# Last stage of a one-core network: two buffers for the values, gate product in place, copies ahead of weight loads, other orders

### What is the reference?

```python
def attn_layer(x, Wqkv, qs, ksc, Wo):
    qkv = x @ Wqkv
    q, k, v = jnp.split(qkv, 3, -1)
    ...
    q = l2norm(q) * qs
    k = l2norm(k) * ksc
    q = q * cos * scale + rotate_half(q) * sin * scale
    k = k * cos * inv + rotate_half(k) * sin * inv
    out = local_attention(q, k, v)
    return out.transpose(0, 2, 1, 3).reshape(b, n, INNER) @ Wo

def ffn_layer(x, g, bln, W1, b1, W2, b2):
    mu = x.mean(-1, keepdims=True)
    var = ((x - mu) ** 2).mean(-1, keepdims=True)
    xn = (x - mu) / jnp.sqrt(var + 1e-05) * g + bln
    a, gate = jnp.split(xn @ W1 + b1, 2, -1)
    return a * jax.nn.gelu(gate, approximate=False) @ W2 + b2

for i in range(DEPTH):
    x = attn_layer(shift_tokens(x), ...) + x
    x = ffn_layer(shift_tokens(x), ...) + x
```

### What does the change do?

`v2` gets two buffers, and the signal of the copies becomes two, one for each. `fn` goes from two buffers to one. `hh` is gone: the gate product is written over `gg`. On SP the value copies of a step are issued first and the weight loads behind them, and `load_w1`/`load_w2` come one step earlier. The orders of the calls on PE, ACT, DVE and POOL are laid out anew. The work itself is the same.

```diff
-        v2 = self.sb("v2", [P, TILES, 2, PAIRS * HD])
+        v2 = self.sb("v2", [P, 2, TILES, 2, PAIRS * HD])
-        fn = self.sb("fn", [P, 2, 2 * SEQ])
+        fn = self.sb("fn", [P, 2 * SEQ])
-        hh = self.sb("hh", [P, 3, 2 * SEQ])
...
         def sp(k):
             s = nc.sync
             l = k // NSEQ
-            if k >= 0 and k % NSEQ == 6 and l + 1 < DEPTH:
-                if l:
-                    s.wait_ge(*z_out.at(last(l - 1) // 2))
-                    s.wait_ge(*rot_in.at(l))
-                load_small(l + 1)
-                load_scales(l + 1, s)
-            for l in range(DEPTH - 1):
-                if k == last(l) + 2:
-                    s.wait_ge(*w_mm.at(last(l)))
-                    load_wo(l + 1)
-                if k == last(l) + 4:
-                    s.wait_ge(*a_mm.at(last(l) // 2, 2))
-                    load_w1(l + 1)
-                    s.wait_ge(*f_mm.at(last(l) // 2))
-                    load_w2(l + 1)
             if 0 <= k < N:
...
-                            s.dma_start(to, v2[w * WIN:(w + 1) * WIN, 0:e, half, :]).then_inc(v_put.sem, 16)
+                            s.dma_start(to, v2[w * WIN:(w + 1) * WIN, k % 2, 0:e, half, :]).then_inc(v_put[k % 2].sem, 16)
+            if k >= 0 and k % NSEQ == 6 and l + 1 < DEPTH:
...
             for l in range(DEPTH - 1):
                 if k == last(l) - 1:
...
+                if k == last(l) + 2:
+                    s.wait_ge(*w_mm.at(last(l)))
+                    load_wo(l + 1)
+                if k == last(l) + 3:
+                    s.wait_ge(*a_mm.at(last(l) // 2, 2))
+                    load_w1(l + 1)
+                    s.wait_ge(*f_mm.at(last(l) // 2))
+                    load_w2(l + 1)
...
@@ values, PE @@
-                    p.wait_ge(*v_put.all(u))
+                    p.wait_ge(*v_put[u % 2].all(u // 2))
...
@@ value, ACT @@
-                if u:
-                    a.wait_ge(*v_put.all(u - 1))
-                a.activation(v2[:, int(x[1]), "ab".index(x[2]), :], PS[:, j % 3, :], ACT.Copy).then_inc(v_out.sem)
+                if u >= 2:
+                    a.wait_ge(*v_put[u % 2].all(u // 2 - 1))
+                a.activation(v2[:, u % 2, int(x[1]), "ab".index(x[2]), :], PS[:, j % 3, :], ACT.Copy).then_inc(v_out.sem)
...
@@ affine, ACT @@
-                if u >= 4:
-                    a.wait_ge(*a_mm.at(u // 2 - 2, 2))
+                if u >= 2:
+                    a.wait_ge(*a_mm.at(u // 2 - 1, 2))
...
@@ gelu, ACT @@
-                    a.wait_ge(*h_in.at(i - 1, c))
+                    a.wait_ge(*f_mm.at(i - 1))
...
@@ order of ACT, second half of a turn @@
             centred(2 * i + 1)
             squared(2 * i + 4, "k0b")
+            root(2 * i + 1)
             value(2 * i + 4, "v0a")
-            root(2 * i + 1)
             length(2 * i + 4, "k0")
...
@@ gated, DVE @@
-                if i:
-                    v.wait_ge(*f_mm.at(i - 1))
-                v.scalar_tensor_tensor(hh[0:m, c, :], PS[0:m, FB[c], :], b1[0:m, u // NSEQ % 2, 0, c:c + 1], gg[0:m, c, :], ALU.add, ALU.mult).then_inc(h_in.sem)
+                v.scalar_tensor_tensor(gg[0:m, c, :], PS[0:m, FB[c], :], b1[0:m, u // NSEQ % 2, 0, c:c + 1], gg[0:m, c, :], ALU.add, ALU.mult).then_inc(h_in.sem)
...
@@ order of PE, second half of a turn @@
             centre(2 * i + 1)
             project(2 * i + 4, "v0a")
+            variance(2 * i + 1)
             turn_qk(2 * i + 3, 1, 1)
-            variance(2 * i + 1)
             scores(2 * i + 3, 0)
             turn_p(2 * i + 2, 0)
...
@@ order of POOL, end of a turn @@
             sine(2 * i + 4, "q0")
+            cosine(2 * i + 4, "q0")
             sine(2 * i + 4, "k0")
-            cosine(2 * i + 4, "q0")
+            add(2 * i + 4, "q0")
             cosine(2 * i + 4, "k0")
-            add(2 * i + 4, "q0")
+            sine(2 * i + 4, "q1")
             add(2 * i + 4, "k0")
-            sine(2 * i + 4, "q1")
```

More of the change, by code:

```diff
@@ L2147, in L3f @@
         got_qk = self.signals("got_qa:16", "got_qb:16", "got_ka:16", "got_kb:16")
-        proj, sqr_in, ss_in, ss_max, ss_ln, ss_rs, normed, v_out, v_put = self.signals(
-            "proj:12", "sqr_in:8", "ss_in:8", "ss_max:4", "ss_ln:4", "ss_rs:4", "normed:8", "v_out:4", f"v_put:{16 * 4 * NW}")
+        proj, sqr_in, ss_in, ss_max, ss_ln, ss_rs, normed, v_out, *v_put = self.signals(
+            "proj:12", "sqr_in:8", "ss_in:8", "ss_max:4", "ss_ln:4", "ss_rs:4", "normed:8", "v_out:4", f"v_put0:{16 * 4 * NW}", f"v_put1:{16 * 4 * NW}")
         sined, cosined, rotated = self.signals("sined:4", "cosined:4", "rotated:4")
@@ L2219, in begin @@
             load_scales(0, a)
-            lmask = hh[:, 0, 0:TILES * 2 * KEYS].rearrange("p (t b k) -> p t b k", t=TILES, b=2)
+            lmask = gg[:, 0, 0:TILES * 2 * KEYS].rearrange("p (t b k) -> p t b k", t=TILES, b=2)
             nc.sync.dma_start(lmask, d["c_local"]).then_inc(got_m.sem, 16)
@@ L2239, in settled @@
             v.wait_ge(*got_m.at(0, 15))
-            v.tensor_copy(lmaskb[:, :, :, :], hh[:, 0, 0:TILES * 2 * KEYS].rearrange("p (t b k) -> p t b k", t=TILES, b=2))
+            v.tensor_copy(lmaskb[:, :, :, :], gg[:, 0, 0:TILES * 2 * KEYS].rearrange("p (t b k) -> p t b k", t=TILES, b=2))
         def sp(k):
@@ L2270, in sp @@
                             to = vw[half * HD + part:half * HD + part + WIN, k % 2, w + shift:w + shift + NW * (e - 1) + 1:NW, :]
-                            s.dma_start(to, v2[w * WIN:(w + 1) * WIN, 0:e, half, :]).then_inc(v_put.sem, 16)
+                            s.dma_start(to, v2[w * WIN:(w + 1) * WIN, k % 2, 0:e, half, :]).then_inc(v_put[k % 2].sem, 16)
+            if k >= 0 and k % NSEQ == 6 and l + 1 < DEPTH:
+                if l:
+                    s.wait_ge(*z_out.at(last(l - 1) // 2))
+                    s.wait_ge(*rot_in.at(l))
+                load_small(l + 1)
+                load_scales(l + 1, s)
             for l in range(DEPTH - 1):
@@ L2402, in ffn_gate @@
                     p.wait_ge(*qk_in.at(min(u + 2, N - 1), 7))
-                p.matmul(PS[0:m, FB[c], :], w1[:, DI + o:DI + o + m], fn[:, i % 2, :], start=True, stop=True).then_inc(g_mm.sem)
+                p.matmul(PS[0:m, FB[c], :], w1[:, DI + o:DI + o + m], fn[:, :], start=True, stop=True).then_inc(g_mm.sem)
             def ffn_up(u, c):
@@ L2409, in ffn_up @@
                 p.wait_ge(*g_in.at(i, c))
-                p.matmul(PS[0:m, FB[c], :], w1[:, o:o + m], fn[:, i % 2, :], start=True, stop=True).then_inc(a_mm.sem)
+                p.matmul(PS[0:m, FB[c], :], w1[:, o:o + m], fn[:, :], start=True, stop=True).then_inc(a_mm.sem)
             def ffn_out(u):
@@ L2418, in ffn_out @@
                 for c, (o, m) in enumerate(CHK):
-                    mm = p.matmul(PS[:, 6, :], w2[0:m, c, :], hh[0:m, c, :], start=(c == 0), stop=(c == 2))
+                    mm = p.matmul(PS[:, 6, :], w2[0:m, c, :], gg[0:m, c, :], start=(c == 0), stop=(c == 2))
                 mm.then_inc(f_mm.sem)
@@ L2438, in pe @@
             project_out(2 * i)
+            turn_qk(2 * i + 2, 0, 1)
             project(2 * i + 3, "k0b")
-            turn_qk(2 * i + 2, 0, 1)
+            centre(2 * i)
+            project(2 * i + 3, "v0a")
+            turn_qk(2 * i + 2, 0, 2)
             turn_back(2 * i - 1, range(FINAL - 1))
@@ L2443, in pe @@
             turn_back(2 * i - 1, range(FINAL - 1, FINAL))
-            turn_qk(2 * i + 2, 0, 2)
-            centre(2 * i)
-            project(2 * i + 3, "v0a")
             turn_qk(2 * i + 2, 0, 3)
@@ L2453, in pe @@
             turn_qk(2 * i + 2, 1, 1)
+            turn_p(2 * i + 1, 0)
             scores(2 * i + 2, 0)
             turn_qk(2 * i + 2, 1, 2)
-            turn_p(2 * i + 1, 0)
             project(2 * i + 3, "k1a")
             turn_qk(2 * i + 2, 1, 3)
+            values(2 * i + 1, 0)
             project(2 * i + 3, "k1b")
+            turn_qk(2 * i + 3, 0, 0)
             project(2 * i + 3, "v1a")
-            values(2 * i + 1, 0)
-            turn_qk(2 * i + 3, 0, 0)
+            turn_p(2 * i + 1, 1)
+            turn_qk(2 * i + 3, 0, 1)
             scores(2 * i + 2, 1)
-            turn_qk(2 * i + 3, 0, 1)
-            turn_p(2 * i + 1, 1)
             project(2 * i + 3, "v1b")
@@ L2470, in pe @@
             values(2 * i + 1, 1)
+            turn_qk(2 * i + 3, 0, 3)
             project(2 * i + 4, "k0a")
-            turn_qk(2 * i + 3, 0, 3)
             project_out(2 * i + 1)
@@ L2486, in pe @@
             values(2 * i + 2, 0)
+            project(2 * i + 4, "k1a")
             turn_qk(2 * i + 3, 1, 3)
-            project(2 * i + 4, "k1a")
+            turn_p(2 * i + 2, 1)
             scores(2 * i + 3, 1)
-            turn_p(2 * i + 2, 1)
             project(2 * i + 4, "k1b")
             project(2 * i + 4, "v1a")
+            values(2 * i + 2, 1)
             ffn_gate(2 * i + 1, 0)
-            values(2 * i + 2, 1)
             ffn_gate(2 * i + 1, 1)
+            project(2 * i + 4, "v1b")
             ffn_gate(2 * i + 1, 2)
```

(87 more changed lines are left out.)

### What did one profiled run look like?

How to read it: one execution, slowest core, us unless ns; L and a number is a source line. 1 busy time by engine, 2 the same in 40 slices (tenths; PEclk the granted TensorE clock), 3 DMA queues, 4 the chain that set the end, 5 groups by cost and what they waited for, 6 DMA issues and landing times.

```text
span 5433.7 us, 115961 instructions
## 1 busy us (share of the span) xinstructions
PE 4849.3 (89%) x45088; PEld 3299.1 (61%) x45088; DVE 3563.5 (66%) x5067; ACT 3519.6 (65%) x6774; POOL 3631.6 (67%) x2257
## 2 busy tenths in 40 slices
PE   6997978886888699998999899989999899989998
PEld 4664767775444366665666566656666666656665
DVE  3553556664999666666666666666666677666665
ACT  2443744443777477776777777767777677767775
POOL 1111312212999788887888788878888788878883
PEclk9998989998999899999999999999999999999999
DMA  0000000001333222222222222232222222222221
GB/s 21 2 2 6 2 12 1 1 1 40 156 156 149 60 60 54 51 71 58 55 60 71 53 60 52 53 75 51 59 59 67 57 61 54 59 70 49 56 59 46
DMA packets 163478, 288.99 MB, mean 53 GB/s; under 512 B 44143, under 2 KB 60278, under 8 KB 158838
## 3 DMA queue, kind: packets, MB, share of 16 engines
q1 hardware_dynamic: 161926, 281.18, 19.7%
q10 hardware_dynamic: 1008, 0.39, 0.0%
HBM read 90.09 MB, written 2.62 MB: 17 GB/s over the span
## 4 chain that ended last, share of the span: by engine, by line
PE 48%; SPq 10%; DMA 2%; issue 2%; ACT 2%; POOL 1%; DVE 1%; ACTq 0%; DVEq 0%; POOLq 0%
PE ps L2306 16%; SPq L2271 9%; PE ps L2364 7%; PE ps L2319 5%; PE ps L2338 5%; PE ps L2351 4%; PE ps L2377 3%; PE ps L2403 2%; DMA L3f_vw<-L3f_v 2%; PE ps L2410 2%; PE ps L2419 2%; PE ps L2333 1%; POOL L3f_t L2896 1%; POOL L3f_raw L2913 1%; SPq L2176 0%
## 5 line engine op out<-in xcount | busy, mean ns | idle before, releaser
L2896 POOL TENSOR_TENSOR L3f_t<-L3f_raw,L3f_rot 128x512 f32<-128x512 f32 x768 | 1141.2, 1508 | 609.4 <-DVE L3f_raw L2721 609.1
L2306 PE MATMUL ps<-L3f_wqkv,all_z 128*128 128x512 f32 x2304 | 1186.3, 622 | 22.9 <-DVE L3f_raw L2721 13.6
L2905 POOL TENSOR_TENSOR L3f_raw<-L3f_raw,L3f_rot 128x1024 f32<-128x1024 f32 x384 | 909.0, 2372 | 3.8
L2913 POOL TENSOR_TENSOR L3f_raw<-L3f_raw,L3f_t 128x1024 f32<-128x1024 f32 x384 | 906.8, 2367 | 3.8
L2704 DVE TENSOR_REDUCE L3f_ss<-L3f_sqr 128x8 f32<-128x512 f32 x768 | 508.9, 677 | 303.9 <-ACT L3f_sqr L2518 296.0
L2721 DVE TENSOR_TENSOR L3f_raw<-ps,L3f_ri 128x512 f32<-128x512 f32 x768 | 508.1, 683 | 294.0 <-ACT L3f_ri L2528 227.7
L2319 PEld LDWEIGHTS ps<-all_ident,L3f_raw 128*128 128x128 f32 x3072 | 380.4, 145 | 342.9 <-issue 308.3
L2306 PEld LDWEIGHTS ps<-L3f_wqkv,all_z 128*128 128x128 f32 x2304 | 416.6, 200 | 263.8 <-issue 203.8
L2518 ACT ACTIVATE L3f_sqr<-ps 128x512 f32<-128x512 f32 x768 | 444.7, 600 | 164.8 <-PE ps L2306 159.9
L2549 ACT ACTIVATE L3f_qz<-ps 64x512 f32<-64x512 f32 x768 | 451.0, 587 | 135.1 <-PE ps L2319 130.3
L2570 ACT ACTIVATE L3f_pT<-ps 64x512 f32<-64x512 f32 x768 | 454.6, 592 | 122.0 <-PE ps L2351 114.1
(11 more groups left out here) (341 smaller groups left out, 9201.9 us busy)
## 6 DMA issues: line engine op xcount, KB each, us to landing
L3f_vw<-L3f_v SPq DMA_DIRECT2D x1344, 128.0 KB, 2.4
L3a_Bs<-L3a_rows SPq DMA_DIRECT2D x16, 2048.0 KB, 7.1
L3a_Cs<-L3a_rows SPq DMA_DIRECT2D x16, 2048.0 KB, 11.7
L3f_vw<-L3f_v SPq DMA_DIRECT2D x192, 64.0 KB, 2.1
L3f_wqkv<-in_L_ffn_Wqkv SPq DMA_DIRECT2D x24, 256.0 KB, 2.9
L3f_wqkv<-in_L_ffn_Wqkv SPq DMA_DIRECT2D x6, 512.0 KB, 3.9
L3f_wo<-in_L_ffn_Wo SPq DMA_DIRECT2D x48, 64.0 KB, 2.3
out<-all_x SPq DMA_DIRECT2D x8, 256.0 KB, 3.7
```

Source lines behind the costliest of these rows:

```text
L2306: p.matmul(PS[:, j % 3, :], Z[:, u % NSEQ, t * P:t * P + P], w, start=True, stop=True).then_inc(proj.sem)
L2896: op = g.tensor_tensor(t[:, :, to], r[:, :, fr], w[:, 1, to].unsqueeze(1).broadcast_to((P, H, WIN)), ALU.mult)
L2905: g.tensor_tensor(r, r, w[:, 0, :].unsqueeze(1).broadcast_to((P, H, HD)), ALU.mult).then_inc(cosined.sem)
L2913: g.tensor_tensor(r, r, t, ALU.add).then_inc(rotated.sem)
```

### How fast was the old version?

| | |
|---|---|
| time, median of 3 runs | 5427.0 us (5415.25 to 5428.8) |
| the profiled execution, its time / its span | 5435.08 us / 5433.7 us |
| PE busy / PE weight load | 4849.3 us (89%) / 3299.1 us (61%) |
| DVE / ACT / POOL busy | 3563.5 (66%) / 3519.6 (65%) / 3631.6 us (67%) |
| chain that ended last, by engine | PE 48%, SP's queue 10%, DMA 2% |
| value copies `vw<-v` | 1344 of 128 KB and 192 of 64 KB |

### Did it help?

The kernel now needs 5.8% less time.

The changed kernel takes 5107.17 us (median of 4, 5106.65 to 5108.11), the one before 5426.52 us (median of 4, 5415.25 to 5428.8): ratio 0.9416, 95% interval 0.9399 to 0.9432, 319 us less. The profiled execution took 5108.11 us with a span of 5106.7 us.

The account below looks back on a forecast made before the run. PE was taken to bound each pair of the last stage, with one hole: 4.9 us of hole plus 2.1 us of half clock, times 48, is 336 us, a floor near 5091 us; with 29 us allowed, 5120 us, range 5065 to 5215.

Parts of the forecast that it names:

- The main cause: Last stage, each pair: ACT's value activation waits for copies reading the only v2; two v2 remove chain and hole, about 4.9 us.
- What bounds the kernel: Last stage: PE bounds the pair, busy 68.97 of 73 us, with one hole in it.
- the floor of about 66.9 us: Last stage: a pair takes 66.9 us once the hole and the half clock behind it are gone.
- The sum: Last stage: 4.9 us of hole and about 2.1 us at half clock, 7.0 us a pair, times 48, 336 us gained.
- The copies ahead of the weight loads: SP's queue: value copies issued before the eight weight loads make the long holes go, the longest seen 13.9 us.
- The allowance of 0.6 us for each pair: Last stage: 29 us kept back for POOL's rotations that feed turn_qk and small waits opened by the new orders.
- POOL is at 91%: Last stage: POOL's 60.85 us of work become 91% of a 66.9 us pair.
- the likeliest case of 5120: Whole kernel: floor near 5091 us with the allowance of 29 us gives 5120 us.
- The feared opposite: PE waits 7.6 us for one half's rotation on POOL in each pair: 5456 us; chance of slower 0.04.
- The orders: New call orders on the engines: may open small waits, covered by 0.6 us for each pair; no gain given for them.

### Why was the prediction right, and where it was not?

**The main cause.** The gain is the second buffer of `v2`, the tile into which ACT evicts the values and from which SP copies them. With all buffers changed and no order touched the kernel took 5107.43 us, the full change took 5107.17; with in place and single `fn` but one `v2` it took 5425.19, as before. With the changed kernel's two buffers kept and only the wait of a single one put back it took 5403.2. Before, ACT's value activation could overwrite the only `v2` only after SP had issued sixteen copies of the sequence before (10.5 us) and the last had landed (2.1 us). SP in turn began them only when the value matmuls two sequences back had freed `vw`. So once in each pair a chain of waits closed: value matmuls, copies, activation, `root` and `normal` (the layer norm's last steps on ACT and DVE, in order behind the activation), and the transposes of the probabilities, which write the PSUM banks that `normal` reads. PE stood still for 4.8 us in the mean. In the two kernels that differ in that buffer alone, 231.4 us of PE's wait go with it and 87 us of PE's busy time.

**What bounds the kernel, said to be PE with one hole in each pair: right.** After the change PE is busy for all of 600 us windows at clock 1.00, and a pair is 67.07 us against the floor of about 66.9 us that was forecast.

**The sum, 4.9 us of hole and 2.1 us of half clock in each of 48 pairs, 336 us: right in kind, a little large.** Measured over the stage they are 231.4 / 48 = 4.8 and 87 / 48 = 1.8 us, together 318.6 us, 17 less than the sum. That this is also what the median moved by, 319 us, is in part luck: the two profiled executions are 308.9 us apart, as PE waits some 10 us more at other places once the wait is gone. The half clock was seen before the change: a granted clock of 0.50, 1.2 GHz, in the 3 us behind a hole, where eight transposes took 1.94 us that take 1.02 us at the full clock. The Trainium skill, TensorE: Matmul & The Clock Gate, section "HAM oscillation — how this bites in real kernels", tells of a kernel whose waits for DMAs put TensorE back to half rate in every tile, and that it stays at full rate where they are hidden. The traces agree: the mean granted clock in the stage went from 0.96 to 0.99 when the wait went.

**The copies ahead of the weight loads, said to remove the long holes of up to 14 us at the changes of layer: this step failed in its cause.** The long holes are gone, and the second buffer is enough for that. With the old place of the loads in SP's queue put back the changed kernel took 5109.4 us, and the kernel with two `v2` and every old order, loads first as well, took 5107.43. The loads only made the copies later, and lateness hurt only while somebody waited for them. While somebody does, the place seems to count: with the wait of a single buffer, the copies first and the new orders, the longest hole of this kind was 6.0 us in place of 14.1; what part of that is the loads' was not taken apart.

**The allowance of 0.6 us for each pair, 29 us, for waits in POOL's loop and small new ones: nearly all of it too much.** POOL is at 91% as forecast, but in the whole stage PE's matmuls wait 3.2 us for its rotations, against 6.8 before; their waits for the norm on DVE rose from 13.6 to 20.4 us. The time, 5107 us, came 13 us under the likeliest case of 5120: the sum was 17 us too large and the allowance nearly 29, and the two errors work against each other, so a part of that closeness is luck. The feared opposite, a wait of one rotation of 7.6 us in each pair, did not show: no matmul waits from 3000 to 4140 us.

**The orders, of which nothing but small new waits was forecast: they give nothing here.** With two `v2` they close about 5 us in a window of 600 us at the changes of layer (594.94 us busy under the old orders, 600.00 under the new), yet the two kernels' medians are 0.3 us apart. In their profiles PE is idle 15.6 us less under the new orders and busy 9.0 us more (4759.9 against 4750.9) for the same instructions: most of what was idle is now busy time. The lines show where: the 2304 projection matmuls take 1170.8 us in place of 1138.3, the gate matmuls 11.5 us less and the two kinds of transposes together 9.3 us less. Four projection matmuls take 1.91 us right behind the scores and 1.72 elsewhere, and under the new orders projections stand there more often. With the wait of one buffer the orders gave 0.5% (5403.2 us), and one swap alone, `root` ahead of the waiting activation in the old order, gave 65 us (5361.93 us) and no more, since behind the activation stands also the `length` that the next norm and projection need.

### What carries over to other kernels?

When the same short wait ends at the same instruction in each turn, follow it back until it meets a buffer that is read by slow copies, and look at who wants to write that buffer: here 8 KB more for each partition gave the whole 5.8%, and the bytes came from a product written in place and a buffer that was two where one did. The Trainium skill, Perfetto Trace Analysis, section "Optimization Strategy", says that the same gap repeating on the engine that should be saturated can mean that buffers are too few; the trace before agrees, with 47 waits of 5.0 us in the mean (233.2 us in all) at one line. Reordering the calls of an engine around a wait moved the wait to the next thing behind it here: `root` put ahead of the waiting activation brought 65 us of 319.

### What did the hardware show that was not expected?

- PE at 600.00 of 600 us busy (new orders) is hardly a faster kernel than PE at 594.94 to 598.71 (old orders, the same buffers): the medians are 5107.17 and 5107.43 us, and the two profiled executions, of which the second was the slowest of its four, 5108.11 and 5114.72. Of the 15.6 us of idle time that went, 9.0 came back as busy time for the same instructions.
- Hole and clock go together, but not for each hole. With the wait of a single buffer put back into the changed kernel, PE waited 3.5 us and started again at 3635.63 us, and the granted clock behind it was 0.50 (1.2 GHz); it waited 1.3 us and started again at 3672.06, and the clock was 1.00 (2.4 GHz). The windows behind the first hole and around the end of the second:

```profile
3637.00:3640.00 3.00, 3.00 (x7) 1.53 (x6) 2.66 (x3) 1.33 (x3) 3.00 (x3) 0.50 0.16 45
```

```profile
3671.00:3674.00 3.00, 1.94 (x8) 1.13 (x9) 1.70 (x4) 2.48 (x7) 3.00 (x2) 1.00 0.47 152
```
